# Moving four projection fills of TensorE in front of layer 0's context, with all engine orders generated anew

## The diff under test

In `tensor_steps`, the fills `q` and `k` of group 1 and `v` of groups 0 and 1 of graph n move from behind layer 0's context to a place in front of it, right behind `q` and `k` of group 0. The banks that the fills take move with them. The strings of `ORDERS` of all engines are new, for every kind of turn except TensorE's turns -1 and 0 (there the order is that of `tensor_steps` alone). No instruction is added or dropped.

```diff
     if exists(one):
         steps += [("T", one, 1, k) for k in range(KB)] + [("q", one, 0), ("k", one, 0)]
+        steps += [("q", one, 1), ("k", one, 1), ("v", one, 0), ("v", one, 1)]
     if n < 0:
         steps += [("warm", 1)]
     if exists(zero):
         steps += [("ctx", zero, 0, i) for i in range(NB)]
     if n < 0:
         steps += [("warm", 2)]
-    if exists(one):
-        steps += [("q", one, 1), ("k", one, 1), ("v", one, 0), ("v", one, 1)]
     if exists(zero):
         steps += [("T", zero, 0, k) for k in range(KB)]
```

The last of the four lines of TensorE's string for the full turns (`'turn'`); its last three fills are the transposes of layer 0, and in the new string the four fills before those are layer 0's context:

```diff
-            "G1 F1 G1 K2 F1 K1 G1 F2 G1 K2 F1 K1 G1 F1 G1 F1 G1 K1 G5 F1 G1"
+            "G1 F1 G1 F1 K1 G1 K1 F2 G1 F1 K2 G1 F1 G2 K1 F1 K2 F1 K1 F1 G3"
```

More of the change, by code:

```diff
@@ L266 @@
         -1: (
-            "X1 H1 X2 H2 A7 H1 A2 H1 A3 H1 A5 X1 A1 X1 A1 H2 A2 H1 A8 X1"
+            "X1 H1 X2 A1 H2 A7 H1 A4 H1 A5 H1 A2 X1 H1 X1 H1 A10 X1 H1"
         ),
         0: (
-            "B15 P1 B2 A1 B1 A1 B1 A1 B3 A1 B1 A1 B1 A2 B2 A5 B3 A3 B1 X1 B2 A1 B1 A2 Q2 A3 X1 A1 Q1 A3 Q2 A1 "
-            "Q1 A3 P1 X1"
+            "B12 P1 B5 A1 B1 A2 B4 A2 B1 A1 B1 A1 B1 A1 B1 A4 B4 A1 B3 A1 Q1 X1 A2 Q1 A1 X1 Q3 A2 Q1 A3 X1 A7 "
+            "P1"
         ),
         'turn': (
[6 rows of a table removed]
[5 rows of a table added]
         ),
         'drain': (
[5 rows of a table removed]
[5 rows of a table added]
         ),
         'last': (
[3 rows of a table removed]
[3 rows of a table added]
         ),
@@ L295 @@
         -1: (
-            "H2 A1 H1 A10 H1 A3 H1 A3 H1 A4 H1 A5 H1 A2 H1"
+            "H1 A1 H1 A1 H1 A17 H1 A2 H1 A4 H1 A1 H1 A2 H2"
         ),
         0: (
-            "B19 A2 B1 A1 B4 A1 B1 A2 B1 A1 B1 A1 B1 A2 B1 A1 B1 A2 B1 A6 B3 Q2 A6 Q4 A3"
+            "B19 A3 B5 A1 B1 A2 B1 A2 B2 A3 B1 A2 B1 A2 B1 A4 B3 Q6 A9"
         ),
         'turn': (
[6 rows of a table removed]
[5 rows of a table added]
         ),
         'drain': (
[4 rows of a table removed]
[4 rows of a table added]
         ),
         'last': (
[3 rows of a table removed]
+            "K1 Q1 F4 M1 Q1 F1 K2 F3 Q1 K2 F4 M1 K1 F2 M1 K1 F1 N1 F1 K1 F2 K1 F2 K1 F1 M1 F1 M1 N1 K1 F2 K1 "
+            "F1 M1 F1 K1 F1 N1 F1 K1 F2 K1 F3 K2 M1 F4 K1 M1 K1 F3 K1 M1 N1 M1 K1 F3 M1 F2 N1 K2 F2 M1 N1 F1 "
+            "N1 K2 N1 M1 N1 M1 N3"
         ),
@@ L322 @@
         -1: (
-            "X3 A2 J1 A2 J1 A1 J1 A1 J1 A5 X2 A1 X1"
+            "X3 J1 A2 J1 A3 J1 A1 J1 A5 X1 A1 X2"
         ),
         0: (
-            "B3 P1 B8 J2 B1 A1 B4 A2 B1 J1 A2 J1 A6 X1 V1 X1 P1 A1 V2 P2 V1 X1"
+            "B1 P1 B4 J1 B6 J2 B1 A1 B4 J1 A2 B1 A4 X1 V1 P1 A1 X1 A4 V1 X1 P2 V2"
         ),
         'turn': (
-            "P1 M1 N1 P1 M1 P1 B1 P1 B4 M1 J1 B1 N1 B5 M1 B1 M1 B1 M1 A1 B3 J1 A1 M1 J1 B1 A3 J1 M1 A5 V1 A1 "
-            "X1 P1 M3 V2 A1 X1 N1 P1 M1 P1 N1 X1 P1 V1"
+            "P1 B1 P1 B1 P1 M1 B2 P1 M1 B1 N1 B5 M1 B1 N1 B1 M2 B4 J1 M1 A1 J1 A1 B1 A1 M1 A1 J2 A1 V1 A1 M1 "
+            "A4 M1 A1 X1 P1 M1 V1 X1 M1 A1 N1 M1 P2 N1 V1 X1 V1 P1"
         ),
         'drain': (
-            "P1 K1 P1 M1 B1 P1 K1 N1 B1 P1 M1 B1 K1 M2 B1 K1 B3 K1 B4 M1 K1 N1 K1 M1 B1 M1 B3 K1 B1 K1 M1 B1 "
-            "P1 M1 K1 V2 P1 M2 P1 N1 K1 M1 V1 P1 V1 N1"
+            "P2 M1 P1 K1 P1 N1 B2 K1 B1 K1 M1 B2 M1 K1 B2 M1 B1 K1 B3 K1 M1 N1 M1 K1 M2 K1 M1 B1 K1 B4 K1 M1 "
+            "B1 M1 P1 N1 V2 K1 P2 V1 M1 P1 V1 N1"
         ),
         'last': (
-            "W1 K1 P1 M1 P1 K1 P1 K1 P1 N1 M1 K1 M1 W1 K1 M1 W1 K1 M1 K1 M1 K1 M1 K1 N1 M1 K1 M2 K1 M1 K1 N1 "
-            "M1 K1 N1 M1 N1 M1 N1"
+            "W1 K1 P1 M1 P1 K1 P1 W1 K1 P1 M1 W1 K1 M1 N1 K1 M1 K1 M1 K1 N1 K1 M1 K1 M2 K1 M2 K1 M1 N1 K1 M1 "
+            "N1 K1 M1 N1 M1 N1"
         ),
@@ L342 @@
         -1: (
-            "X1 H1 X2 H3 J1 H2 J1 H1 J1 X2 H1 J1 H2 X1"
+            "X1 H1 X2 H4 J1 H2 J1 H1 J1 X2 J1 H1 X1 H1"
         ),
         0: (
-            "R1 P1 J1 X1 P1 J3 X1 S1 X1 G1 S1 G1 S2 P1"
+            "X1 P1 R1 P1 X1 J4 S3 P1 X1 G1 S1 G1"
         ),
         'turn': (
-            "K2 G1 P1 K1 X1 K3 N1 K5 J1 K1 G1 K6 S1 K1 J1 K2 N1 K2 R1 K1 S1 K1 J1 G2 K1 J1 K7 P1 K3 X1 K4 S1 "
-            "K1 X1 K1 S1 P1 K2 G1 K1 G1 K1 S1 N1 K1 P1 S1 N1 K1"
+            "K1 P1 K5 G1 K5 J1 G1 K3 J1 K1 J1 K1 N1 X1 K3 N1 K4 R1 K1 S1 J1 K3 S1 G2 K3 X1 K4 S1 K3 S1 P1 G1 "
+            "K1 X1 K3 P1 K1 P1 S1 G1 K4 N1 K1 S1 N1 K1"
         ),
         'drain': (
-            "K5 P1 K1 G1 K4 G1 K5 N1 K6 S1 K2 G1 K3 S1 N1 K1 G1 R1 K8 P1 K3 P1 K5 S1 P1 S1 K1 G1 K1 G1 S2 K3 "
-            "N2"
+            "K2 G1 P1 K2 G1 K13 N1 K3 S1 K2 G1 K2 S1 K3 G1 K5 N1 K2 R1 K4 P1 K4 P1 K1 P1 K2 S2 K1 G2 S2 N2 K2"
         ),
         'last': (
-            "K2 P1 G1 K2 G1 K2 S1 K2 S1 K3 G1 K1 G1 K14 N6"
+            "K2 P1 G1 K2 G1 K2 S1 K1 S1 K3 G1 K2 G1 K8 N1 K2 N1 K4 N4"
         ),
```

## What the kernel has to compute

```python
def _L0_gnn_ref(h, adj, ...):
    adj_tri = jnp.triu(adj, k=1)
    diag_mask = jnp.triu(adj, k=0) - adj_tri
    for l in range(2):
        m_left = jnp.einsum('bsh,oh->bso', h, W_left[l])
        m_right = jnp.einsum('bsh,oh->bso', h, W_right[l])
        u_left = jnp.einsum('bih,bjh->bij', h, m_left) / temper
        u_right = jnp.einsum('bih,bjh->bij', h, m_right) / temper
        u = u_left * adj_tri + u_left * diag_mask + u_right * jnp.swapaxes(adj_tri, 1, 2)
        delta_exp_u = jnp.exp(u) * adj
        attention = delta_exp_u / (jnp.sum(delta_exp_u, axis=2, keepdims=True) + 1e-10)
        h_lin = jnp.einsum('bsh,oh->bso', h, W_lin[l]) + b_lin[l]
        ctx = jnp.matmul(attention, h_lin)
        h = jax.nn.relu(_layer_norm(ctx, ln_a[l], ln_b[l]))
    return h

def _L1_gnn_ref(input_graph, adj, ...):
    q, k, v = (_split_heads(input_graph @ W + b) for W, b in ((Wq, bq), (Wk, bk), (Wv, bv)))
    scores = jnp.einsum('bhqd,bhkd->bhqk', q, k) / jnp.sqrt(HD)
    scores = jnp.where(adj > 0, scores + beta * adj, -9e15)
    return jnp.einsum('bhqk,bhkd->bhqd', jax.nn.softmax(scores, axis=-1), v)

x = _layernorm(x + _L0_gnn_ref(x, adj, ...))
x = _layernorm(x + _L1_gnn_ref(x, adj, ...))
```

## Baseline

| quantity | value |
|---|---|
| time, median of 3 runs | 1967.36 us (1966.89 to 1970.29) |
| the profiled execution | 1966.04 us, span 1964.3 us |
| TensorE (PE) busy | 1904.5 us, 97% of the span |
| VectorE (DVE) busy | 1747.0 us, 89% |
| ScalarE (ACT) busy | 1608.9 us, 82% |
| GpSimd (POOL) busy | 1321.3 us, 67% |
| DMA, share of 16 engines (queue q1) | 90.8% |
| TensorE's granted clock, share of full speed | 0.986 |

### Its profile

One profiled execution on the slowest core, in us unless ns is written; L12 is line 12 of the kernel. 1 busy time (PEld: TensorE's weight loads), 2 busy tenths in 40 slices (PEclk: granted clock), 3 DMA queues, 4 the chain that ended last, 5 costly groups with the idle time before them and its releaser, 6 DMA issues.

```text
span 1964.3 us, 50135 instructions
## 1 busy us (share of the span) xinstructions
PE 1904.5 (97%) x17612; PEld 1291.2 (66%) x17612; DVE 1747.0 (89%) x4163; ACT 1608.9 (82%) x3022; POOL 1321.3 (67%) x1723
## 2 busy tenths in 40 slices
PE   8999999999999999999999999999999999999797
PEld 4566666766666666666766666676666666666566
DVE  4457999999999999999999999999999999999987
ACT  4447898888879888897988889888888988889877
POOL 4275666867667586666858666685766758666776
PEclk9899999999999999999999999999999999999889
DMA  6116999998999999999999999999999999999987
GB/s 198 60 39 137 182 199 196 182 194 179 201 200 186 191 188 189 190 193 204 178 197 179 194 190 191 203 187 184 187 196 196 195 189 186 182 183 189 196 187 146
DMA packets 917531, 355.67 MB, mean 181 GB/s; under 512 B 798624, under 2 KB 892576, under 8 KB 917280
## 3 DMA queue, kind: packets, MB, share of 16 engines
q1 hardware_dynamic: 917280, 352.47, 90.8%
HBM read 119.54 MB, written 37.75 MB: 80 GB/s over the span
## 4 chain that ended last, share of the span: by engine, by line
PE 56%; DVE 17%; ACT 14%; issue 9%; POOL 3%; DMA 2%; SPq 0%; DVEq 0%; ACTq 0%; POOLq 0%
PE work L746 30%; PE scores L879 5%; PE work L817 5%; PE work L819 4%; DVE scores L1252 4%; PE work L818 4%; DVE p_split L1263 3%; PE heads_out L914 3%; ACT p_split L1068 2%; ACT scores L1049 2%; DVE erow L1173 2%; DVE hw_lo L1135 2%; ACT nat L998 2%; ACT work L1021 2%; PE heads_out L916 2%
## 5 line engine op out<-in xcount | busy, mean ns | idle before, releaser
L1252 DVE CUSTOM_DVE_ANT_0 scores<-scores,bias 128x512 f32<-128x512 f32 x768 | 523.2, 694 | 21.8 <-PE scores L879 20.8
L1049 ACT ACTIVATE scores<-scores,neg_max 128x512 f32<-128x512 f32 x708 | 470.5, 671 | 67.0 <-DVE neg_max L1252 66.8
L1263 DVE SCALAR_TENSOR_TENSOR p_split<-scores,p_split 128x512 f16<-128x512 f32 x708 | 477.9, 682 | 35.8 <-ACT p_split L1068 33.6
L1068 ACT ACTIVATE p_split<-scores 128x512 f16<-128x512 f32 x708 | 422.4, 608 | 6.6 <-DMA pT<-p_split 1.1
L879 PE MATMUL scores<-k_stack,q_stack 96*128 96x512 f16 x768 | 276.0, 385 | 11.9 <-DVE p_split L1263 4.6
L914 PE MATMUL heads_out<-v_sb,pT 128*128 128x66 f16 x2976 | 247.9, 192 | 6.1 <-DMA pT<-p_split 3.6
L914 PEld LDWEIGHTS heads_out<-v_sb,pT 128*128 128x128 f16 x2976 | 211.8, 98 | 44.8 <-issue 8.7
L916 PE MATMUL heads_out<-v_sb,pT 128*128 128x34 f16 x2976 | 238.8, 179 | 0.0
L916 PEld LDWEIGHTS heads_out<-v_sb,pT 128*128 128x128 f16 x2976 | 192.3, 97 | 50.7 <-issue 1.3
L817 PE MATMUL work<-hl_hi,e_hi 128*128 128x386 f32 x512 | 194.6, 380 | 4.5 <-POOL e_lo L1397 2.7
L1407 POOL TENSOR_TENSOR erow<-erow,adjT_sb 128x512 f32<-128x512 f32 x128 | 165.5, 1293 | 35.2 <-ACT erow L979 35.2
(11 more groups left out here) (148 smaller groups left out, 6011.3 us busy)
## 6 DMA issues: line engine op xcount, KB each, us to landing
qk_dram<-qk_split SPq DMA_DIRECT2D x96, 256.0 KB, 3.0
q_stack<-qk_dram SPq DMA_DIRECT2D x144, 128.0 KB, 3.1
k_stack<-qk_dram SPq DMA_DIRECT2D x144, 128.0 KB, 3.6
adjT_sb<-in_adjT SPq DMA_DIRECT2D x64, 256.0 KB, 3.1
bias<-in_adj SPq DMA_DIRECT2D x64, 256.0 KB, 3.3
xT_stage<-in_xT SPq DMA_DIRECT2D x48, 256.0 KB, 3.1
rows<-in_x SPq DMA_DIRECT2D x16, 768.0 KB, 5.2
out<-rows SPq DMA_DIRECT2D x64, 192.0 KB, 2.7
```

The lines of the kernel that those rows point to most:

```text
L1049: nc.scalar.activation(exponentials(s), scores[s % SCORES][:, :], ACT.Exp, bias=neg_max[:, s % UNITS:s % UNITS + 1], scale=-1.0).then_inc( ...
L1068: nc.scalar.mul(p_split[:, lane % SPLITS, 0, :], exponentials(s), 1.0 if pooled(s) else P_SCALE).then_inc(p_hi_done, 1)
L1252: nc.vector.tensor_tensor_reduce(out=scores[s % SCORES][:, :], in0=scores[s % SCORES][:, :], in1=bias[:, i, :], scale=-1.0 / SCORE_SCALE, ...
L1263: nc.vector.scalar_tensor_tensor(out=p_split[:, lane % SPLITS, 1, :], in0=exponentials(s), scalar=P_SCALE, in1=p_split[:, lane % SPLITS, 0 ...
```

## Timing with the edit

Change in run time: +5.1%.

The changed kernel takes 2068.49 us (median of 4 runs, 2065.32 to 2069.2), the kernel before on the same chip 1968.82 us: a ratio of 1.0509 with a 95% interval of 1.049 to 1.0527, so 5.1% slower. The profiled execution has a span of 2067.5 us against 1964.3, 103.2 us more.

A forecast was written before the change was run, and what follows sets the result against it. TensorE was taken to bound the kernel, with no work removed. Full turns' 56 us plus turn 0's 5.5 us, less 10 us won back, made 51 us slower: 2018 us, range 1978 to 2045.

The forecast's parts named there:

- TensorE has no slack there: In full turns TensorE is busy 118.60 of 120 us, so a new stall finds almost no slack to hide in.
- The cover of the norm chain is taken away: Behind layer 0's context, eight microseconds of matmuls beside the chain to the normalised rows shrink to 1.5 us.
- The idle time of a turn: Around layer 0's transposes: 3.1 us idle before, about 1 us among them; some 4 us in each of 14 turns.
- old small waits: TensorE waits in full turns that new orders might win back: at most 1.4 us a turn, half of it counted.
- The price of a stall as its idle time alone: Stalls at layer 0's transposes were counted as idle time only, 56 us over 14 full turns, with no clock cost.
- Turn 0: In turn 0 attention offers no filler behind layer 0's context, so the stall costs about 5.5 us.
- The rival, new orders that fill the gap: Behind layer 0's context: faster chain, held-back attention fills the rest, old waits mostly cleared; 1955 us, chance of faster 0.14.

## Looking back

### Why the time rose by 5.1%, and where the prediction was too low

The prediction was a slower kernel, 2018 us, with 1978 to 2045 us as its range; the time was 2068.49 us, outside it. The direction and the place were right; one cost, the lower clock behind each stall, was put at nothing. The main cause is that the fills no longer cover the work of other engines behind layer 0's context: TensorE's idle time rose by 57.1 us, and the same matmuls, part of them at half clock behind the new stalls, were busy for 46.1 us more, 103.2 us together.

**TensorE has no slack there: right.** Before the change it was busy for 118.60 us of 120 in the full turns, and the idle time that the change made went into the time. In 13 full turns the new waits sum to 57.9 us.

**The cover of the norm chain is taken away: right, and the main cause.** The forecast said that the norm chain, which normalises the rows of layer 0's context on ACT, DVE and POOL, would be left without matmuls beside it. Behind the context these engines need about 5 us until the first normalised rows can be transposed. Before, 8 us of projections ran on TensorE meanwhile; after, 1.5 us of attention steps are left, and TensorE stands idle. With one score matmul moved out of the way, its wait for the normalised rows stood alone in the trace, 3.63 us in each turn, with the first transpose 5.1 us behind the context, and the time was the same (2066.28 us). With the fills moved but the old orders kept (only the steps that empty the banks exchanged places on ScalarE and VectorE), the wait before the first transpose was 5.8 us a turn and the time 2117.7 us; with only the two value fills moved in the old orders, 1.46 us and 2021.0 us. So the loss follows the uncovered part of the chain, and the fills' place is enough to cause it. The reverse was not shown: with the new orders kept and the fills, or the values alone, put back behind the context, the kernel took 2244.8 and 2213.71 us, as the context itself then waited up to 2.9 and 5.7 us for the exponentials.

**The idle time of a turn, forecast as 4 us less about 0.7 us won back: right.** Measured were 4.42 us of idle time in one turn after (2.18, 1.07 and 1.17 us), and on average over 13 turns 4.5 us (57.9 in all) against 0.9 us before (11.8 in all), a net 3.5 us. Of the old small waits half was expected to vanish; all of them did. The forecast put the end of the context's last matmul at 381.6 us, where its modelled end lies; the next matmul starts at 381.43 us, a slip of 0.2 us a turn that hardly counts.

**The price of a stall as its idle time alone: wrong.** This is the step that failed. I summed idle microseconds and let all later matmuls run at their old rate, without a reason. A full turn became longer by 6.5 us (122.93 against 116.42 us between normalisations), about 3 us more than the 3.5 us of idle time explain. After each stall the granted clock fell from 1.00 to 0.50, from 406 to 416 us in the turn shown, and the products of 128x512 behind it started 0.43 us apart instead of the 0.22 us at the full clock. With useless matmuls put into the stall the clock stayed mostly full, and the kernel took 2045.07 us, 23 us less, although each of 14 turns had 14 matmuls more; the first transpose came no earlier behind the context (5.3 us with and without them), so the gain lies behind the stall. That is about half of the 3 us a turn; the rest is not isolated by a run. Three microseconds in 14 turns are 42 us: with them the forecast of 2018 us becomes 2060 us.

The Trainium skill, "TensorE: Matmul & The Clock Gate", section Terms, gives the penalty of a throttled time as that time times the share of pulses held back. For 10 us at half clock that is an estimate of 5 us; the turns here show about 3 us. A likely reason, which no run isolates, is that TensorE still waited during part of those 10 us (1.17 us for the softmax, and for the normalised rows between the transposes).

**Turn 0, forecast as 5.5 us: right for the idle time.** The first product of turn 1's layer 1 comes at 167.36 us instead of 161.72 us, 5.6 us later, with one wait of 5.81 us for the normalised rows in front of the transposes, where the kernel before had none for them. The products behind it start 0.43 us apart up to 170.30 us, so the clock adds to this stall too.

**The end, not forecast.** Up to the last normalisation of layer 0 (1881.2 against 1786.5 us) 94.7 us are lost; the 8.5 us of the last two turns hold the half-rate start behind the last stall (mean clock 0.57 from 1880 to 1888 us), and what else is in them was not taken apart.

**The rival, new orders that fill the gap:** they did not fill it. With the fills moved the new strings were 49 us faster than the old ones with places exchanged, an estimated 16 us of which is a wait of the value products that only the kernel with the old ones has. The normalisations started 4.5 us behind the start of the context's last matmul instead of 5.5 us, as ScalarE took them up at once; the chain in front of them was as long as before (4.4 against 4.3 us). These orders leave 1.5 us of attention steps in the gap. The last score matmul there stood 2.18 us for VectorE's part of the softmax, so what is left to put there waits for the same engines; orders that hold back more attention work were not tried.

### What to carry to other kernels

Before moving independent work from behind a step to in front of it, find the chain that runs on other engines behind that step, and ask which matmuls are left beside it; on an engine that is 99% busy, as here, the uncovered part goes into the time. Add to the idle time what the clock takes afterwards, read from rows at either level, and look at the start-to-start distance of matmuls behind a stall, and at the busy time of the same matmuls before and after: the share of busy time hides it (94% here against 97%), the busy time itself does not (46.1 us more). In an in-order queue the largest wait in the list need not be the one that sets the time: move the waiting instruction behind the next one and see which wait remains.

### What the hardware showed that was not expected

A stall with one short matmul in it was enough here for the clock to fall. In the turn shown after the change, TensorE stood idle for 2.18 us, ran one score matmul of 0.39 us and stood idle again; at 406.0 us the granted clock fell to 0.50. It stayed there for some 10 us, although TensorE was busy for most of them: matmuls followed each other without a gap from 411.3 us on, and the clock was full again between 416 and 417 us (0.86 in that microsecond, 1.00 in the next). Useless matmuls of 3 us a turn, put into the gaps, paid for themselves and 23 us over the kernel. The Trainium skill, "TensorE: Matmul & The Clock Gate", section "What's actually happening", describes a gate that passes fewer clock pulses after idle time; the granted clock of 0.50 here agrees.
